# A Mamba-2 layer with a gated product: scans grouped at a block's end, transposes between units, eight masked-matrix slots

## What was changed

The masked matrices get eight slots instead of four. On TensorE a block's units 0 and 1 run back to back, then the transposes of this block's second half of x, unit 2, the transposes of the next block's first half, unit 3, and then scans 0 to 3 (in the last block of a group scans 0 and 1 run before unit 2, outside the pair loop). VectorE, ScalarE and the semaphore counts follow that order. At a group's end the first y_hi, the first rest and the first squares move up into the last block, and the sum-of-squares matmul moves inside the second half's matmuls of each tile, in front of the last three.

```diff
-        m_sb = sb("m_sb", [P, 4, SC])
+        m_sb = sb("m_sb", [P, 8, SC])
...
             def y_hi(g, c):
-                act.wait_ge(y_mul, g * (2 * GB) + (2 * GB + (t >= TT // 2)))
+                act.wait_ge(y_mul, g * (2 * GB) + (2 * (b0 + 4) + (t >= TT // 2)))
...
             # ScalarE, one()
                 decay(k, 0)
+                decay(k, 1)
                 act.wait_ge(wo_in[par], (k - par) * 8 + 16)
...
-                decay(k, 1)
...
                 decay(k, 2)
+                if ahead:
+                    x_tanh(k + 1, 1, nxt)
                 if ahead == 2:
                     split_hi(k + 11, nxt)
-                if ahead:
-                    gate_tanh(k + 1, 0, nxt)
                 decay(k, 3, heads=(0,))
-                if ahead:
-                    x_tanh(k + 1, 1, nxt)
-                decay(k, 3, heads=(1,))
                 if last:
                     y_hi(g, 0)
                 if ahead:
-                    gate_tanh(k + 1, 1, nxt)
+                    gate_tanh(k + 1, 0, nxt)
+                decay(k, 3, heads=(1,))
                 if last:
                     y_hi(g, 1)
+                    square(g, 0)
+                if ahead:
+                    gate_tanh(k + 1, 1, nxt)
...
             # VectorE, one(), the order after score(k, 0, 0) and score(k, 0, 1)
+                score(k, 1, 0)
+                if ahead:
+                    x_tap(k + 1, 0, 1, nxt)
+                score(k, 1, 1)
+                if ahead:
+                    x_tap(k + 1, 0, 2, nxt)
+                    x_tap(k + 1, 0, 3, nxt)
+                    x_tap(k + 1, 1, 1, nxt)
+                x_times_dt(k, 1, par)
+                if ahead:
+                    x_tap(k + 1, 1, 2, nxt)
+                    x_silu(k + 1, 0, nxt)
+                    x_tap(k + 1, 1, 3, nxt)
+                score(k, 2, 0)
+                score(k, 2, 1)
+                if ahead:
+                    x_silu(k + 1, 1, nxt)
+                score(k, 3, 0)
+                if last:
+                    dve.wait_ge(wo_in[par], (k - par) * 8 + 16)
+                    y_skip(k, 0, par)
+                    rest(g, 0)
+                if ahead:
+                    gate(k + 1, 0, nxt)
+                score(k, 3, 1)
                 if ahead:
                     x_times_dt(k + 1, 0, nxt)
+                if not last:
+                    if ahead:
+                        gate(k + 1, 1, nxt)
+                    dve.wait_ge(wo_in[par], (k - par) * 8 + 16)
                     y_skip(k, 0, par)
                     y_skip(k, 1, par)
...
             # TensorE
-            def one(k, par, g, ahead=True):
+            def one(k, par, g, ahead=True, last=False):
+                for j in range(2):
+                    pe.wait_ge(out_free, g * TT + (j + 1))
+                    if ahead:
+                        unit(k + 10, par, j)
+                turn(k, 1, par)
                 pe.wait_ge(ms_done, g * TT + 1)
-                for b in range(BATCH):
-                    if b < 2:
-                        pe.wait_ge(out_free, g * TT + (b + 1))
-                    if b > 0:
-                        scan(k, b - 1, par)
-                    if ahead:
-                        unit(k + 10, par, b)
-                        if b >= 2:
-                            turn(k + 1, b - 2, 1 - par)
-                scan(k, BATCH - 1, par)
+                if last:
+                    scan(k, 0, par)
+                    scan(k, 1, par)
+                if ahead:
+                    unit(k + 10, par, 2)
+                    turn(k + 1, 0, 1 - par)
+                    unit(k + 10, par, 3)
+                if not last:
+                    scan(k, 0, par)
+                    scan(k, 1, par)
+                scan(k, 2, par)
+                scan(k, 3, par)
...
             # TensorE, burst(); c counts the halves of the token tiles
-                    if c % 2 == 1:
-                        pe.wait_ge(red_done, g * TT + (t + 2))
-                        pe.wait_ge(ms_done, g * TT + (t + 1))
-                        pe.matmul(yp[:, 0, SS + t:SS + t + 1], red[:, :], ones[:, 0:1], start=True,
-                                  stop=True).then_inc(ss_done, 1)
                     for i, n in parts:
...
+                        if c % 2 == 1 and (i, n) == (3, 0):
+                            pe.wait_ge(red_done, g * TT + (t + 2))
+                            pe.wait_ge(ms_done, g * TT + (t + 1))
+                            pe.matmul(yp[:, 0, SS + t:SS + t + 1], red[:, :], ones[:, 0:1], start=True,
+                                      stop=True).then_inc(ss_done, 1)
```

More of the change, by code:

```diff
@@ L548, in one, with square @@
                 if ahead:
-                    gate_tanh(k + 1, 1, nxt)
+                    gate_tanh(k + 1, 0, nxt)
+                decay(k, 3, heads=(1,))
                 if last:
                     y_hi(g, 1)
+                    square(g, 0)
+                if ahead:
+                    gate_tanh(k + 1, 1, nxt)
+            def square(g, t):
+                act.wait_ge(red_done, g * TT + (t + 1))
+                act.activation(sq[:, :, :], y_sb[:, :, t * P:(t + 1) * P], ACT.Square).then_inc(sq_done, 1)
             def burst(g, final=False):
[L554 to L558, removed]
                 if final:
@@ L564, in burst @@
                         y_hi(g, 2 * t + 2)
-                        square(t + 1)
+                        square(g, t + 1)
                         y_hi(g, 2 * t + 3)
@@ L776, in _ @@
             x_times_dt(0, 0, 0)
-            x_times_dt(0, 1, 0)
             def score(k, b, h):
@@ L783, in score @@
                 dve.wait_ge(exp_done, k * 8 + (u + 1))
-                dve.scalar_tensor_tensor(m_sb[:, u % 4, :], df[:, u % 2, 0:SC], 1.0, g_sb[:, b, :],
+                dve.scalar_tensor_tensor(m_sb[:, u, :], df[:, u % 2, 0:SC], 1.0, g_sb[:, b, :],
                                          ALU.min, ALU.mult).then_inc(m_done, 1)
@@ L789, in y_skip @@
                 x = x_act[:, par, q * HALF:(q + 1) * HALF]
-                dve.wait_ge(diag_done, k * 4 + (2 * q + 4))
+                dve.wait_ge(diag_done, k * 4 + (2 * q + 6))
                 dve.scalar_tensor_tensor(x, x, wo_raw[:, par, HID + 1:HID + 2], yp[:, q, :],
@@ L798, in one @@
                 score(k, 0, 1)
-                for b in (1, 2):
-                    if ahead:
[L801 to L809, removed]
+                score(k, 1, 0)
@@ L810, in one @@
+                if ahead:
[8 more added lines that the diff above has]
+                score(k, 3, 1)
                 if ahead:
                     x_times_dt(k + 1, 0, nxt)
-                score(k, 3, 0)
-                dve.wait_ge(wo_in[par], (k - par) * 8 + 16)
@@ L814, in one @@
-                if last:
+                if not last:
+                    if ahead:
+                        gate(k + 1, 1, nxt)
+                    dve.wait_ge(wo_in[par], (k - par) * 8 + 16)
                     y_skip(k, 0, par)
[L816 to L824, removed]
-                    y_skip(k, 1, par)
@@ L827, in burst, with rest @@
-            def burst(g, final=False):
[L828 to L832, removed]
+                    y_skip(k, 1, par)
+            def rest(g, c):
+                t, b0 = chunk_tile(c)
+                dve.wait_ge(yhi_done, g * (2 * TT) + (c + 1))
+                dve.tensor_tensor(r(yt_lo[:, c % 2, :, :]), y_sb[:, b0:b0 + 4, t * P:(t + 1) * P],
+                                  yt_hi[:, c % 2, :, :], ALU.subtract).then_inc(ylo_done, 1)
@@ L838, in sum_squares @@
                                       ALU.add).then_inc(red_done, 1)
-                rest(0)
-                rest(1)
+                rest(g, 1)
+                sum_squares(0)
                 if not final:
                     gate(g * GB + GB, 1, 0)
-                sum_squares(0)
-                if not final:
-                    x_times_dt(g * GB + GB, 1, 0)
                 y_skip(g * GB + (GB - 1), 1, 1)
@@ L856, in burst @@
                     if t + 1 < TT:
-                        rest(2 * t + 2)
+                        rest(g, 2 * t + 2)
                         sum_squares(t + 1)
@@ L863, in burst @@
                     if t + 1 < TT:
-                        rest(2 * t + 3)
+                        rest(g, 2 * t + 3)
                     if final:
@@ L984, in _ @@
         def _(pe):
-            pe.sem_inc(diag_done, 2)
+            pe.sem_inc(diag_done, 4)
             pe.sem_inc(out_done, FIRST)
@@ L1082, in _ @@
             turn(0, 0, 0)
-            turn(0, 1, 0)
             def scan(k, b, par):
@@ L1095, in scan @@
                                          xs[:, par, 2 * b + j, h * HD:(h + 1) * HD],
-                                         m_sb[:, (2 * b + h) % 4, cols], start=(j == 0), stop=(j == 1),
+                                         m_sb[:, 2 * b + h, cols], start=(j == 0), stop=(j == 1),
                                          skip_group_check=True)
```

(21 more changed lines are left out.)

## The program it belongs to

```python
zxbcdt = hidden_states @ in_proj_w.T            # gate, x, B, C, dt
xBC = silu(causal_conv(xBC, 4 taps) + conv_b)
dt  = softplus(dt + dt_bias);  Adt = -exp(A_log) * dt
# chunked scan; over a whole sequence it equals, per head,
#   y[i] = sum_{j<=i} (C[i].B[j]) * exp(cum[i]-cum[j]) * dt[j]*x[j]  +  D*x[i]
y = y * silu(gate)
yg = y.reshape(b, l, G, GROUP_SIZE)
y = (yg * rsqrt(mean(yg*yg) + EPS)).reshape(b, l, DIN) * norm_w
x = layernorm(x + y @ out_proj_w.T)
x = layernorm(x + (x@gate_w.T * (x@up_w.T)) @ down_w.T)   # int weights times scales
```

## Where the time went without the edit

| | |
|---|---|
| time, median of 3 runs | 1785.26 us (1782.85 to 1786.85) |
| profiled execution's own time / its span | 1782.65 us / 1780.8 us |
| busy: PE, DVE, ACT, POOL | 97%, 74%, 56%, 30% |
| mean granted TensorE clock | 0.992 of full speed |
| chain that ended last | PE 81%, issue 5%, DVE 2%, ACT 1% |
| chain by line | L997 projection 45%, L1144 output product 19%, L1094 scan 10%, L1072 transposes 3% |
| DVE tap L687, mean of one | 741 ns, x432 |
| DVE score m_sb L784, mean of one | 551 ns, x512 |
| one scan (L1094 x8) / four transposes (L1072 x4), chain, steady block | 0.80 us / 0.44 us |
| one block (four units, four scans, eight transposes), L997 unit to unit | 575.12 to 591.20 us, 16.08 us |
| first scan of a group, PE idle for DVE m_sb L784 | 1.77 us |
| first sum-of-squares matmul of a burst, PE idle for DVE red L837 | 0.80 us |

### Profiler output for the unedited kernel

One profiled execution on the slowest core, in us unless ns is written; L12 is line 12 of the kernel. 1 busy time (PEld: TensorE's weight loads), 2 busy tenths in 40 slices (PEclk: granted clock), 3 DMA queues, 4 the chain that ended last, 5 costly groups with the idle time before them and its releaser, 6 DMA issues.

```text
span 1780.8 us, 33313 instructions
## 1 busy us (share of the span) xinstructions
PE 1730.7 (97%) x8672; PEld 1308.7 (73%) x8672; DVE 1313.5 (74%) x2040; ACT 992.6 (56%) x1985; POOL 540.7 (30%) x460
## 2 busy tenths in 40 slices
PE   7899999999999999999999999999999999999998
PEld 6677777777777777777777777777777777688876
DVE  6887888688868886888688868886888688872235
ACT  5455765476547654765467546754676467532221
POOL 2554343134313431343134313430443134210000
PEclk9899999999999999999999999999999999899999
DMA  4125543054305440544044404440444054202100
GB/s 154 59 89 163 129 126 101 19 129 125 101 18 130 124 102 17 130 123 103 15 130 122 107 15 129 122 107 15 123 114 123 14 129 113 75 26 70 46 24 35
DMA packets 175610, 160.06 MB, mean 90 GB/s; under 512 B 68896, under 2 KB 151072, under 8 KB 175392
## 3 DMA queue, kind: packets, MB, share of 16 engines
q1 hardware_dynamic: 175520, 159.22, 33.5%
HBM read 150.23 MB, written 8.91 MB: 89 GB/s over the span
## 4 chain that ended last, share of the span: by engine, by line
PE 81%; issue 5%; DVE 2%; ACT 1%; POOL 1%; DVEq 0%; ACTq 0%; POOLq 0%
PE ip L997 45%; PE ip L1144 19%; PE yp L1094 10%; PE ip L1201 3%; PE tr L1072 3%; DVE red L837 1%; POOL work L377 1%; PE yp L1137 1%; ACT df L510 0%; ACT df L508 0%; DVE work L746 0%; ACT work L483 0%; ACT yt_hi L518 0%; DVE m_sb L784 0%; ACT wo_hi L532 0%
## 5 line engine op out<-in xcount | busy, mean ns | idle before, releaser
L997 PE MATMUL ip<-x_hi,w_hi 128*128 128x512 f32 x1264 | 528.0, 418 | 1.8 <-DVE xc L687 1.7
L997 PE MATMUL ip<-x_hi,w_lo 128*128 128x512 f32 x1264 | 502.9, 398 | 0.0
L997 PE MATMUL ip<-x_lo,w_hi 128*128 128x512 f32 x1264 | 500.5, 396 | 0.0
L687 DVE SCALAR_TENSOR_TENSOR xc<-ip,prm,xc 128x510 f32<-128x510 f32 (+2 forms) x432 | 320.2, 741 | 165.5 <-ACT xc L437 164.4
L997 PEld LDWEIGHTS ip<-x_hi,w_hi 128*128 128x128 f32 x1264 | 238.0, 188 | 90.1 <-issue 42.2
L784 DVE SCALAR_TENSOR_TENSOR m_sb<-df,g_sb 128x384 f32<-128x384 f32 x512 | 277.0, 551 | 19.1 <-issue 16.2
L997 PEld LDWEIGHTS ip<-x_hi,w_lo 128*128 128x128 f32 x1264 | 238.8, 189 | 57.0
L997 PEld LDWEIGHTS ip<-x_lo,w_hi 128*128 128x128 f32 x1264 | 239.8, 190 | 47.4
L508 ACT ACTIVATE df<-cum_i,neg_cum_j 128x256 f32<-128x256 f32 x512 | 239.3, 467 | 22.3 <-issue 17.4
L437 ACT ACTIVATE xc<-ip,prm 128x512 f32<-128x512 f32 x144 | 112.0, 777 | 231.6 <-PE ip L997 218.8
L1094 PE MATMUL yp<-m_sb,xs 128*64 128x256 f32 (+1 forms) x2048 | 225.0, 341 | 14.6 <-DVE m_sb L784 14.6
(11 more groups left out here) (113 smaller groups left out, 2085.9 us busy)
## 6 DMA issues: line engine op xcount, KB each, us to landing
w_raw<-in_pack SPq DMA_DIRECT2D x64, 514.5 KB, 3.6
wo_raw<-out_pack SPq DMA_DIRECT2D x64, 257.0 KB, 3.5
cum_i<-cum_scratch SPq DMA_DIRECT2D x128, 128.0 KB, 2.3
cum_i<-cum_scratch SPq DMA_DIRECT2D x128, 112.0 KB, 2.3
cum_i<-cum_scratch SPq DMA_DIRECT2D x128, 96.0 KB, 2.2
cum_i<-cum_scratch SPq DMA_DIRECT2D x128, 80.0 KB, 2.2
cum_i<-cum_scratch SPq DMA_DIRECT2D x128, 64.0 KB, 2.3
g_scratch<-work SPq DMA_DIRECT2D x8, 768.0 KB, 3.6
```

Of the source, the lines that this page charges most:

```text
L687: dve.scalar_tensor_tensor(o[:, :, s:], i[:, :, :L - s], prm[:, par, col + 3 - s:col + 4 - s], o[:, :, s:], ALU.mult, ALU.add).then_inc(co ...
L997: last = pe.matmul(bank, r(w[:, par, at:at + P]), r(x[:, c, q * HALF:(q + 1) * HALF]), start=(n == 0), stop=(n == 3 * KC - 1))
```

## Timing with the edit

The edit cost 2.4% of the run time.

| | before | changed |
|---|---|---|
| median, us | 1785.35 (1782.85 to 1786.85) | 1828.4 (1825.17 to 1828.99) |
| ratio of the times | | 1.024, 95% interval 1.0225 to 1.0255 |
| span of the profiled execution, us | 1780.8 | 1827.2 |
| mean granted TensorE clock | 0.992 | 0.986 |

A forecast was written before the change was run, and what follows sets the result against it. TensorE, busy 97% of the span, was taken to bound the kernel. 1785 + 33 (ring) + 3 (last group) - 6 (early squares) - 5 (group's start) + 2 (blocks) = 1812 us, range 1783 to 1838 us.

The forecast's parts named there:

- a ring through VectorE: In a group's output product, the late sum-of-squares matmul makes a step about 6.5 us against 5.85 us: +33 us.
- the last group: The last group's output product also carries the normalisation: +3 us.
- The early squares: Earlier squares remove a wait of 0.8 us at each group's start, beside the output product: -6 us.
- The blocks: Per block, fewer switches and grouped scans gain 0.3 to 0.6 us, stalls cost 0.4 to 0.8 us: +2 us.
- the group's start: The first scan of a group no longer waits 1.8 us, a later stall gives back part: -5 us.

## Review

### Why the prediction was right

The kernel was forecast slower, at 1812 us within 1783 to 1838 us; it took 1828.4 us.

**The main cause was named, and its size was nearly right, in part by luck.** The prediction said that moving the one-column sum-of-squares matmul nine matmuls later makes a ring through VectorE: the scale, one rest, the 1.9 us reduction, the accumulation and the next rest, and then nine matmuls, about 6.5 us a tile against 5.85. That made +33 us in 56 steps, and +3 for the last group; with -6 for earlier squares, +30 in all. Measured: the step rose from 5.85 to 6.52 us, the eight bursts together by 27.9 us net of the earlier squares. The ring's parts were right to 0.15 us (4.43 us through VectorE, 2.15 of matmuls; in the trace 4.30 and 2.20). But the rounded 0.6 us a step was too little for seven groups (0.67), and the last group was far over-priced, 3 us and its seven steps: its step was 6.26 us before and 6.51 after, since the normalisation had lengthened it already, and its burst lost 1.5 to 1.8 us. The two errors cancel in part. That move alone, made on the kernel before, gave 1822.0 us against 1785.1. Undone alone in the changed kernel, it gave 1791.5 us against 1828.4. It is worth 37 us either way, of a loss of 43: some 33 us of it lie in the bursts (seven of 4.5 us and 1.5 to 1.8 us in the last), the rest outside them, in part in units that ran at half clock. With the matmul left late and only one rest of 0.6 us taken out of the ring, the step fell to 5.91 us and the kernel to 1793.5 us, so the ring is the mechanism, not the matmul's place on TensorE. The ring needs VectorE to take its work strictly in program order. The Trainium skill, TensorE: Matmul & The Clock Gate, in the section "Architectural detail: the array is 16× 32×32, not 1× 128×128", says that VectorE's and ScalarE's queues are strictly first in, first out; the traces agree: the rest, whose input ScalarE had finished at 500.82 us, started only at 502.85 us, 0.10 us after the scale that waited 2.57 us.

**The early squares** were put at -6 us (a wait of 0.8 us at each burst). With the matmul back in its place, a burst took 47.2 us against 47.95: 0.7 us each, as forecast. What the prediction left out is the other end: the rest that moved up with the squares stands ahead of VectorE's last score in the group's last block, TensorE's last scan waits 1.0 us for it, and that block takes 16.64 us against 16.08. Of the 6 us some 1 us is left. No run moved this part back by itself.

**The blocks** were put at about nothing: 0.3 to 0.6 us gained by fewer switches and scans side by side, 0.4 to 0.8 us lost by waits for taps. Measured: a steady block took 16.0 us against 16.08. (Two slips in the prediction's working change nothing: it took 2.81 us for a unit behind a unit from 24 matmuls in 5.74 us, which give 2.87, though 2.80 us was measured; and it made 22 us of 0.4 us times 64 blocks, which are 26.) Both terms were somewhat small: four scans take 2.75 us side by side instead of 3.20 apart, and without waits the block would be 15.2 us (5.72 + 0.53 + 2.91 + 0.36 + 2.97 + 2.75), 0.8 us less; the wait ahead of unit 2 is 0.7 to 0.9 us. With the matmul back in its place, ScalarE's first tap put ahead of the scaling of the output weights and two VectorE taps ahead of a score, the kernel took 1772.7 us: 0.65 us of that wait went, and 0.45 us of it came back ahead of the next transposes and unit. So two chains of taps hold the block, one just behind the other.

**The term that failed is the group's start**, "the first scan of a group no longer waits 1.8 us, of which a later stall gives back part (-5 us)". It was +15.8 us in the six groups that follow a jump of the loop. The scan's wait did go, but the wait that replaced it is 3.8 us, because ScalarE's first tap, which needs only unit 0, had been put behind two decays that need VectorE's first scores, and those start 2.7 us late after the jump. With the tap ahead of the decays again, the idle was 1.8 us and the six first blocks took 103.7 us instead of 125.7; the kernel took 1826.2 us all the same, since that order costs every other block 0.4 us. The other part of the loss is the clock: after the idle of 3.8 us the granted clock fell to its lower level, 0.50 of full or 1.2 GHz, and the next unit took 4.4 to 5.3 us instead of 2.9. Of the 15.8 us some 9 are such units at half clock and some 7 are idle time. In the last group, whose blocks are reached without the jump, the same order cost no such wait: 1.54 us from the transposes to unit 2. By the spans of the profiled executions the change cost 46 us where 27 were forecast (43 by the medians): the groups' starts are 21 us above their term, the bursts 2 us below theirs, the rest within 1 us.

### What to carry to other kernels

Before an operation is moved later in one engine's queue, follow what waits for its result around to where it returns to that engine: if the sum of that ring (here 4.3 us through VectorE and 2.2 us of matmuls) exceeds the engine's own step (5.85 us), each pass costs the difference, however idle the other engines look. Taking one member out of the ring helps by its length, here 0.6 us, until the engine's own step binds. When work is moved up to shorten one stage, look at what it now stands ahead of: here a burst gained 0.7 us and the block before it lost 0.6. And when the order on one engine is changed, check the first pass after a loop's jump apart from the steady state: a tap that waited for nothing but its own input was cheap there until it stood behind work with a late producer.

### What the runs showed of the hardware

- Four scans side by side took 2.75 us instead of 3.20 us as four pieces between other matmuls, 0.15 us for each joint. The trace of before shows 0.17 to 0.36 us of idle ahead of the weight load at changes between the two kinds of matmul.
- VectorE stood still for 2.7 us at each group's start, and the profile names no releaser ("issue"). It does so in both kernels, and not in the last group, which is reached by straight code. The trace has a hint that this is the fetching of code after the jump: in each of the twelve idles of the two kernels a DMA packet of queue q14, kind instruction, starts 0.3 to 0.6 us after the idle begins (in the changed kernel at 717.1 us in the idle of 716.8 to 719.5), and in the 22 us around the changed kernel's last group start (1453 to 1475 us) that queue has none. No run tried it.
- After some 3.8 us of idle on TensorE at a group's start the clock fell to 1.2 GHz in most groups but not in all: in the changed kernel and the two runs of it with that idle left (3.6 to 4.0 us) in 17 groups of 18, the exception a unit 2 that ran at full clock after 3.74 us. After 2.7 us of idle it fell in one group of six. After 1.7 to 2.0 us it fell in 8 of 24: two of six in the kernel before, where the next unit took 4.5 us instead of 3.0, four with the late matmul put into that kernel, and one of six in each of the two runs with ScalarE's tap first. The Trainium skill, TensorE: Matmul & The Clock Gate, Part 1, names two states of this clock, 1.2 GHz when the engine has idled and 2.4 GHz when it is busy; the stretches at 0.50 and 1.00 agree.
